# Sixteen unread products at the start, and a gate pipeline with the scores one unit further ahead

### What is the reference?

```python
x = L0_attn_x                                  # 8 x 512 x 128, one sequence a core
xn = _layernorm(x, axis=-1)
s = _L0_attn_ref(xn, Wq, Wk, Wv, Wo, bo)       # causal attention, 16 heads of 8
g = _silu(_L0_ffn_ref(xn, ...))                # 6 layers: local attention and a gated feed-forward
return x + s * g

# _L0_attn_ref
scores = jnp.einsum('bhqd,bhkd->bhqk', q, k) / jnp.sqrt(jnp.float32(HD))
scores = jnp.where(causal, scores, -jnp.inf)
attn = jax.nn.softmax(scores, axis=-1)
ctx = jnp.einsum('bhqk,bhkd->bhqd', attn, v)
return ctx.transpose(0, 2, 1, 3).reshape(b, n, D) @ Wo + bo
```

### Which lines change?

VectorE first clears half of the mask's tile, and TensorE multiplies it with itself sixteen times into the bank `tp`, whose content nothing reads; GpSimd's cast of the mask waits for these products. In the loop over the first eight units the scores now run two units ahead of the shifted products and three ahead of the values; step 1 issues no shifted product, and the last ones follow after the loop. The turn of the first finished tile moves from step 6 to step 7, and the waits that go with it are moved too.

```diff
+WARM = 16
@@ gpsimd
             pool.wait_ge(mask_in_sem, 16)
+            pool.wait_ge(f_warmed, 1)
             nc.gpsimd.tensor_copy(causal[:, :, :, :].rearrange("p a b c -> p (a b c)"), maskf[:, MASKS:MASKS + 1024]).then_inc(f_causal_ready, 1)
@@ vector
+            nc.vector.memset(causal[:, 0, :, :], 0.0).then_inc(f_warm_ready, 1)
             for a in (x, xa):
                 nc.vector.memset(a[64:128, 0:1], 0.0).then_inc(edge_ready, 1)
...
-                if u >= 4 and u % 4 == 1:
+                if u >= 4 and u % 4 == 2:
                     normalise(u // 4 - 1)
@@ tensor
+            pe.wait_ge(f_warm_ready, 1)
+            for _ in range(WARM):
+                done = mm(tp[:, 0, :], causal[:, 0, 0, :], causal[:, 0, :, :].rearrange("p a c -> p (a c)"), start=True, stop=True)
+            done.then_inc(f_warmed, 1)
             pe.wait_ge(ident_in, 16)
@@ turn_most
-                    pe.wait_ge(f_oF_ready, past((u - 2) // 4))
+                    pe.wait_ge(f_oF_ready, past((u - 3) // 4))
@@ turn_normed
-                    pe.wait_ge(f_q2_ready, 12)
+                    pe.wait_ge(f_q2_ready, 14)
@@ for s in range(1, ALONE): turn_most(s - 1)
                 gate_scores(s)
                 if s == 1:
                     project(3)
-                gate_shifted(s - 1, 0)
+                    continue
+                gate_shifted(s - 2, 0)
+                if s == 7:
+                    turn_normed(0)
+                if s >= 3:
+                    gate_values(s - 3)
+                gate_shifted(s - 2, 1)
                 if s == 6:
-                    turn_normed(0)
-                if s >= 2:
-                    gate_values(s - 2)
-                gate_shifted(s - 1, 1)
-                if s == 5:
                     turn_values(0)
+
+            gate_shifted(ALONE - 2, 0)
+            gate_values(ALONE - 3)
+            gate_shifted(ALONE - 2, 1)
```

More of the change, by code:

```diff
@@ L240, in build @@
          f_max_ready, f_max_turned, f_q2_ready, f_shifted, f_exp_ready, f_p_ready, f_values_ready, f_o_copied, f_o_turned,
-         f_ri_ready, f_o_normed, f_oc_turned, f_oF_ready, f_y_ready, f_sa_ready, f_v_zeroed, f_causal_ready) = (
+         f_ri_ready, f_o_normed, f_oc_turned, f_oF_ready, f_y_ready, f_sa_ready, f_v_zeroed, f_causal_ready, f_warm_ready, f_warmed) = (
              sem("f_" + name) for name in (
@@ L244, in build @@
                  "max_ready max_turned q2_ready shifted exp_ready p_ready values_ready o_copied o_turned "
-                 "ri_ready o_normed oc_turned oF_ready y_ready sa_ready v_zeroed causal_ready").split())
+                 "ri_ready o_normed oc_turned oF_ready y_ready sa_ready v_zeroed causal_ready warm_ready warmed").split())
         (lt_ready, proj_ready, sq_ready, prod_ready, v_ready, added, n2_ready, rn_step, log_ready, seeded, normed, turned,
```

### What did one profiled run look like?

One profiled execution on the slowest core, in us unless ns is written; L12 is line 12 of the kernel. 1 busy time (PEld: TensorE's weight loads), 2 busy tenths in 40 slices (PEclk: granted clock), 3 DMA queues, 4 the chain that ended last, 5 costly groups with the idle time before them and its releaser, 6 DMA issues.

```text
span 518.6 us, 22525 instructions; the slowest of 8 cores (513.7 to 518.6 us)
## 1 busy us (share of the span) xinstructions
PE 486.7 (94%) x9310; PEld 356.1 (69%) x9310; DVE 408.3 (79%) x731; ACT 349.4 (67%) x669; POOL 324.4 (63%) x361
## 2 busy tenths in 40 slices
PE   4799898899999999999999999999999999999973
PEld 2467675466776777777777777767777777667872
DVE  2635457788999889988999889998998989988323
ACT  2335434666777778777787778777787787687533
POOL 3012224777778678876788667886678876776210
PEclk9979999999999999999999999999999999999778
DMA  8600000116112202131321213211232101211000
GB/s 221 220 3 3 2 3 1 32 43 193 29 41 83 85 23 64 44 121 47 102 69 44 77 71 107 83 43 40 100 115 84 43 23 55 86 42 45 3 1 22
DMA packets 14901, 32.58 MB, mean 63 GB/s; under 512 B 2256, under 2 KB 3664, under 8 KB 14544
## 3 DMA queue, kind: packets, MB, share of 16 engines
q1 hardware_dynamic: 14800, 31.13, 19.2%
HBM read 19.07 MB, written 0.26 MB: 37 GB/s over the span
## 4 chain that ended last, share of the span: by engine, by line
PE 78%; DVE 7%; issue 5%; ACT 4%; POOL 3%; POOLq 0%; ACTq 0%; DVEq 0%
PE front L988 22%; PE tp L1065 8%; PE tq L1000 8%; PE so L1056 7%; PE front L1088 6%; PE so L1024 5%; PE so L890 5%; PE tp L1038 4%; PE front L1096 3%; DVE rots L698 3%; PE so L1017 2%; PE front L838 2%; PE front L852 1%; POOL rots L405 1%; PE tp L906 1%
## 5 line engine op out<-in xcount | busy, mean ns | idle before, releaser
L988 PE MATMUL front<-wattn,x 128*128 128x512 f32 x288 | 146.5, 603 | 2.6 <-DVE rots L698 2.2
L413 POOL TENSOR_TENSOR rots<-rots,rn 128x512 f32<-128x512 f32 x96 | 99.1, 1043 | 54.8 <-DVE rn L722 51.3
L405 POOL TENSOR_TENSOR rots<-rots 128x512 f32<-128x512 f32 x96 | 120.8, 1276 | 3.7 <-DVE rots L698 3.7
L698 DVE TENSOR_TENSOR rots<-front,ltable 128x1024 f32<-128x1024 f32 x96 | 114.9, 1217 | 1.0 <-PE tq L1000 0.5
L425 POOL TENSOR_TENSOR p<-p,rinv 128x512 f32<-128x512 f32 x48 | 50.0, 1042 | 45.6 <-DVE rinv L754 45.6
L540 ACT ACTIVATE sq<-front 128x512 f32<-128x512 f32 x96 | 57.3, 597 | 21.3 <-PE front L988 21.1
L1056 PEld LDWEIGHTS so<-pT,vbuf 64*64 64x64 f32 x3072 | 50.9, 138 | 23.7 <-ACT pT L573 21.9
L435 ACT ACT_TABLE_LOAD x47 | 60.3, 1283 | 1.6 <-PEq L1182 0.8
L1000 PE MATMUL tq<-ident,rots 128*128 128x128 f32 x384 | 60.2, 280 | 0.1
L706 DVE TENSOR_REDUCE n<-sq 128x16 f32<-128x1024 f32 x48 | 58.3, 1215 | 0.4
L1056 PE MATMUL so<-pT,vbuf 64*64 64x32 f32 x3072 | 56.3, 223 | 1.8 <-ACT pT L573 1.8
(11 more groups left out here) (136 smaller groups left out, 826.0 us busy)
## 6 DMA issues: line engine op xcount, KB each, us to landing
vbuf<-vbuf SPq DMA_DIRECT2D x48, 192.0 KB, 2.4
wattn<-in_wattn SPq DMA_DIRECT2D x20, 256.0 KB, 3.7
wattn<-in_wattn SPq DMA_DIRECT2D x2, 1664.0 KB, 11.5
wffn<-in_wffn SPq DMA_DIRECT2D x6, 537.5 KB, 5.7
wattn<-in_wattn SPq DMA_DIRECT2D x6, 512.0 KB, 5.6
vbuf<-vbuf SPq DMA_DIRECT2D x36, 64.0 KB, 2.2
wattn<-in_wattn SPq DMA_DIRECT2D x4, 384.0 KB, 4.5
vbuf<-in_mask SPq DMA_DIRECT2D x1, 864.0 KB, 7.7
```

What stands on the lines that cost most here:

```text
L405: nc.gpsimd.tensor_tensor(own, own, other, ALU.add).then_inc(added, 1)
L413: nc.gpsimd.tensor_tensor(r3, r3, rn[:, n % 2, at:at + H // 2].unsqueeze(2).broadcast_to([128, H // 2, DH]), ALU.mult).then_inc(normed, 1)
L698: nc.vector.tensor_tensor(rots[:, qk::2, part].rearrange("p k (h d) -> p k h d", d=DH), src.unsqueeze(1).broadcast_to([128, 2, H // 2, DH] ...
L988: mm(pj[:, i % 2, :], x[:, 128 * t:128 * t + 128], wattn[:, l % 2, 512 * i:512 * i + 512], start=True, stop=True).then_inc(proj_ready, 1)
```

### How fast was the old version?

| | |
|---|---|
| time, median of 3 runs | 521.34 us (521.04 to 521.47) |
| profiled execution | 520.36 us |
| its span, slowest core (core 1) | 518.6 us |
| spans of the eight cores | 513.7 to 518.6 us |
| TensorE busy (matmul) | 486.7 us, 94% |
| VectorE, ScalarE, GpSimd busy | 408.3, 349.4, 324.4 us |
| TensorE in the chain that ended last | 78% |

### What was expected?

Savings in the first 62 us should reach the end nearly whole, since TensorE fills the rest. 1.9 + 3.3 + 0.6 = 5.8 us on the profiled core, taken as 4.6 us: predicted 516.7 us, range 513.8 to 519.4.

### Faster or slower?

Faster: a run takes 1.0% less time than it did.

The kernel takes 516.41 us after the change (median of four runs, beside 521.19 us for the kernel before on the same chip). The ratio is 0.9899, with a 95% interval of 0.9875 to 0.9922. The profiled execution took 514.9 us. The medians here are over all runs and the ratios leave disturbed ones out: one of the four had TensorE's clock low on a whole die and took 561.72 us, and without it the median is 516.04 us.

The account below looks back on a forecast made before the run.

Parts of the forecast that it names:

- The start: Before the first scores: projections at the upper clock, then the mask's cast, ending at 12.45 us, as next bound; gain 1.9 us.
- The clock in the heavy units: From 22.9 us in the profiled core: work run at a granted 0.51 needs about 3.3 us less at full clock.
- The hole: Behind project(3), about 22.9 us: waits of 0.7 us (maxima) and about 1.2 us (first exponentials) stay; idle falls some 0.6 us.
- The tail: At 55.6 us: the 1.15 us tile-copy wait goes, about 1.1 us of waiting for exponentials returns; net nothing.
- From core to time: Whole kernel: 5.8 us on the profiled core taken as 4.6 us, since a core without the drop gains only about 2.5 us.
- The strongest rival: Clock raised too early, TensorE idles, clock falls in heavy units, drain adds 1.1 us: 521.6 us; within 0.2% had chance 0.05.

### Why was the prediction right, and which of its terms were off?

The main cause of the gain is the new order of the eight heavy units, under which TensorE's clock no longer falls there. With the order alone the kernel took 0.9936 of its time (0.9912 to 0.9959), a gain of 3.3 us. The whole change gained 5.3 us by its ratio (4.1 to 6.5), and the sixteen unread products at the start alone 2.3 us (1.1 to 3.5).

In the kernel before, TensorE idled 1.40 us, worked 1.16 us and idled 1.20 us behind the last projection, and on four of the eight profiled cores the clock was then granted at 0.51 to 0.75 of its upper level for the next 6.8 us, 0.51 being the lower of its two levels, 1.2 GHz, for almost all of that stretch. That cost the worst core 3.0 us (45.58 us for the heavy units, against 42.54 on a core that kept its clock), and the time is that of the slowest core. The Trainium skill, "TensorE: Matmul & The Clock Gate", section "What's actually happening", says that the array's clock is held at half rate by default and released by activity. The traces agree: eleven unread products in these idle times, with the order of all other work kept, removed the fall on all eight cores.

How much of the 3.3 us is the clock is known less well. On cores with the clock held the new order saves 0.78 us of waits; the rest of what it saves in the heavy units, 1.2 us in the mean of the cores and 3.0 us on the worst, is clock. The eleven products, which can give only the clock, brought 1.5 us of time (0.5 to 2.6).

- **The start.** The prediction took 1.9 us from the first scores: the projections at full clock, and then the cast of the mask as the next bound, at 12.45 us. That the projections would run at full clock is right. The new bound is right on the core that was forecast: its first score went from 14.41 to 12.74 us, and its last wait is for that cast, which ended 0.24 us later than in the trace of before (12.69 against 12.45 us). It held on two of the eight cores. On the other six the queries' copies still came last, and on five of these the first score began 3.77 us after the projections, where it had been 5.6 us. The size was 1.7 us on the forecast core, 1.55 us in the mean of eight, and only 0.8 us on the core whose input came last. There TensorE idled 2.09 us behind the unread products, its clock fell to 0.50, and the first score began 4.73 us after the projections: the fall cost it 1.0 us. With the products alone the kernel measured a ratio of 0.9956 (0.9933 to 0.9978), which is 2.3 us (1.1 to 3.5).
- **The clock in the heavy units.** The prediction priced it at 3.3 us, as if all work of the 6.8 us at a clock of 0.51 shrank with the clock. It was 3.0 us. The same work, without a wait in either, took 6.78 us on the core that fell and 3.74 us on one that did not. That is a factor of 0.55 and not 0.51; sixteen shifted products, for one, went from 2.08 to 1.16 us. That "the clock holds on most cores" was too careful, since it held on all eight. A shorter fall did happen, but elsewhere than I looked: in the start of the late core.
- **The hole.** One wait for the maxima (0.7 us) and one for the first exponentials (1.2 us) were forecast to remain of 2.6 us. They are 0.76 and 1.21 us, so 0.63 us went, as forecast.
- **The tail.** The forecast was nothing net. The waits of 1.15 us for the tile's copy and of 0.21 us behind it went, and waits of 0.99 and 0.20 us for exponentials stand in the added tail: 0.17 us less. With the 0.63 us of the hole this makes up the whole overlap of 0.78 us on cores with the clock held (42.55 against 41.77 us).
- **From core to time.** For the slowest core the sum was 5.8 us, and it was cut to 4.6 us because cores without the fall gain less; the size of the cut was a judgement. Measured were 5.3 us by the ratio, 4.8 us between the medians, and 5.4 us in the spans of the profiled executions. The reason given holds: the shortest core moved by 2.6 us, against "about 2.5" in the forecast. On the forecast core itself the first 62 us shrank by 1.67 + 3.82 = 5.5 us. The step that missed is that the opening "should reach the end nearly whole". It does in the mean (456.8 and 457.0 us for the rest of the span), but from core to core the rest lies anywhere from 455.7 to 459.4 us over the six profiled kernels, and with it which core is the slowest. One source is a second fall of the clock, near the end, that the prediction does not name. The slowest core before had it too: 420 us into the rest its granted clock was 0.55 for 4 us, and its rest took 458.6 us, against 455.9 to 456.9 us on the seven others. After the change two other cores had it, with rests of 458.6 and 458.0 us against 456.3 to 456.7 us. So the span of the core that had been slowest shrank by 7.5 us, 2.0 us of it in a rest that the change did not touch. Of the two cores that were slowest after, at 513.2 us, one was the late core and the other the one with the rest of 458.6 us, although its scores had begun 1.9 us earlier. That the slowest span moved by 5.4 us, near the forecast, is in part luck.
- **The strongest rival**, that the early clock is spent before it is needed and falls again, is what happened to the start of one core. It cost that core 1.0 us, and it did not reach the heavy units.

With the order alone the kernel measured a ratio of 0.9936 (0.9912 to 0.9959) and all cores took 41.76 to 41.78 us for the heavy units; with the unread products alone two of eight cores still fell and took 45.3 us. So the order holds the clock and the products at the start do not, though they may make the fall rarer. With unread products in both places and the order of before the ratio was 0.9901 (0.9863 to 0.9938), not told apart from the whole change by the time, and 0.78 us longer in the heavy units by the trace.

Two things stay open. The order alone is 0.35% better than the unread products in the holes alone (0.9936 and 0.9971), which is 1.8 us, where the traces account for 0.78 us. The intervals of the two meet, and the rest of the span averaged 456.8 and 457.5 us in the two profiled executions, which may be chance. Four cores of the kernel with the products in the holes had rests of 457.8 to 458.8 us without the second fall, and what made them long is not known.

### What carries over to other kernels?

Look at the granted clock core by core, not on the slowest core alone: where some cores of eight fall behind the same idle time and others don't, the time of the slowest core mostly pays the whole fall, and closing or splitting that hole gains more than its idle time (here up to 3.8 us in the heavy units for 0.78 us less of waits). Unread products in a hole are a quick test of whether the clock is at stake there; real work moved into it is better, by the overlap. A warm-up at the start pays only as far as the next bound (on two cores the mask's cast). It pays less on a core whose input comes long after it ends (2.09 us here), and it costs a little where the input comes first (0.2 to 0.3 us).

### What did the runs show of the hardware?

- A fall of the clock came behind short waits: 1.40 and 1.20 us with 1.16 us of work between them brought it down on four of eight cores in one kernel and on two of eight in another. Waits of 0.76 and 1.21 us with 2.7 us of work between them (23.97 to 26.68 us on core 0) brought it down on none of sixteen.
- Which cores fall differs from execution to execution: cores 1, 2, 4 and 7 in one profile and cores 0 and 7 in one of another kernel with the same holes, while all eight showed the same waits.
- The granted clock of the profile stood at 1.00 over the cold start, where the durations say otherwise. The second pair of projections took 1.91 us before the change, as it did on core 0 after it at a granted 0.50, and 1.02 us on core 1 after the change. Core 1 before:

```profile
8.80:12.40 3.60, 3.55 (x4) 1.51 (x5) 0.00 (x0) 0.69 (x1) 0.98 (x2) 1.00 1.02 316
```

- A second fall comes near the end, and the change did not touch it: on six of the 48 profiled cores of the six kernels the clock was at 0.50 to 0.63 for the 4 us that begin 420 us after the start of the woven part, and their rests took 458.0 to 459.4 us. The other 42 stood at 1.00 there. On core 1 before, TensorE had waited 0.55 and 0.47 us just ahead of it, as it had on core 7, which kept its clock. Core 1 before, then cores 1 and 2 after, whose rests were 456.6 and 458.6 us:

```profile
480.00:484.00 4.00, 4.00 (x75) 3.60 (x76) 0.00 (x0) 1.82 (x4) 2.53 (x3) 0.55 0.02 5
...
470.00:480.00 10.00, 8.55 (x239) 6.96 (x238) 3.23 (x8) 7.38 (x14) 5.46 (x7) 1.00 0.15 45
...
470.00:480.00 10.00, 8.79 (x158) 7.33 (x157) 3.12 (x7) 5.94 (x13) 5.57 (x8) 0.75 0.16 48
```
